# Gated cross-attention with a mixture of experts on one core: the start-up of the expert tiles reordered, two more tiles unrolled, and the last wait moved to SyncE

**Trace summary.** How to read it: one execution, slowest core, us unless ns; L and a number is a source line. 1 busy time by engine, 2 the same in 40 slices (tenths; PEclk the granted TensorE clock), 3 DMA queues, 4 the chain that set the end, 5 groups by cost and what they waited for, 6 DMA issues and landing times.

```text
span 712.2 us, 21586 instructions
## 1 busy us (share of the span) xinstructions
PE 684.3 (96%) x6793; PEld 619.9 (87%) x6794; DVE 478.2 (67%) x1246; ACT 339.7 (48%) x708; POOL 315.4 (44%) x420
## 2 busy tenths in 40 slices
PE   7899999999999997989999999999999999999992
PEld 6799999999999886878998998998989989989881
DVE  5787888887878866775575565665755656656551
ACT  4677777777677654333343342332433423324320
POOL 7324676777765647733232232332322323323323
PEclk9999999999999999999999999999999999999997
DMA  6244545455444553326332332333323323333322
GB/s 193 63 135 128 169 140 177 150 158 181 143 148 146 173 149 100 88 31 173 58 45 45 47 52 51 45 53 53 45 45 57 46 47 45 50 55 45 50 28 30
DMA packets 53087, 64.73 MB, mean 91 GB/s; under 512 B 4577, under 2 KB 48743, under 8 KB 52903
## 3 DMA queue, kind: packets, MB, share of 16 engines
q1 hardware_dynamic: 38479, 44.89, 21.1%
q0 software_dynamic: 14448, 19.06, 16.5%
q10 hardware_dynamic: 104, 0.04, 0.0%
HBM read 38.34 MB, written 25.54 MB: 90 GB/s over the span
## 4 chain that ended last, share of the span: by engine, by line
PE 54%; POOL 4%; issue 2%; DVE 2%; DMA 1%; DVEq 0%; POOLq 0%
PE banks L1514 26%; PE banks L1536 26%; PE banks L1526 2%; POOL routed L745 2%; POOL l_exp L728 1%; DMA out_dram<-prob_t,meta 1%; DVE prob L1141 0%; POOL out_dram L766 0%; DVE prob_t L1159 0%; POOL rstd L701 0%; DVE xn_t L1148 0%; DVE prob_t L1163 0%; POOL x_res L712 0%; DVE v_area L1143 0%; DVEq L600 0%
## 5 line engine op out<-in xcount | busy, mean ns | idle before, releaser
L868 ACT ACTIVATE stage<-banks,bias_t 128x256 f32<-128x256 f32 x312 | 131.0, 471 | 269.8 <-PE banks L1514 267.3
L1514 PE MATMUL banks<-xn_t,w_hi 128*128 128x256 f16 x1248 | 208.1, 274 | 2.8 <-DVE xn_t L1148 2.8
L766 POOL DMA_INDIRECT out_dram<-prob_t,meta x78 | 123.6, 1584 | 192.3 <-DVE prob_t L1163 177.2
L1514 PE MATMUL banks<-xn_t,w_lo 128*128 128x256 f16 x624 | 170.7, 274 | 0.0
L1536 PE MATMUL banks<-w_hi,v_area 128*128 x624 | 170.1, 273 | 0.0
L1536 PE MATMUL banks<-w_lo,prob 128*128 x624 | 170.1, 273 | 0.0
L1536 PE MATMUL banks<-w_hi,prob 128*128 x624 | 170.1, 273 | 0.0
L1514 PEld LDWEIGHTS banks<-xn_t,w_hi 128*128 x1248 | 122.3, 98 | 17.8 <-issue 3.3
L1143 DVE TENSOR_TENSOR v_area<-stage,prob 128x512 f16<-128x512 f32 x156 | 108.3, 694 | 5.4
L1159 DVE SCALAR_TENSOR_TENSOR prob_t<-banks,arena 128x256 f32<-128x256 f32 x78 | 32.8, 420 | 117.0 <-PE banks L1536 115.0
L745 POOL DMA_INDIRECT routed<-row,pos x64 | 70.9, 1108 | 27.9 <-issue 14.6
(11 more groups left out here) (215 smaller groups left out, 978.1 us busy)
## 6 DMA issues: line engine op xcount, KB each, us to landing
stage<-in_L_ffn_w_dram SPq DMA_DIRECT2D x32, 512.0 KB, 3.8
x_row<-routed SPq DMA_DIRECT2D x39, 265.0 KB, 2.8
x_in<-in_x_dram SPq DMA_DIRECT2D x16, 256.0 KB, 3.5
x_res<-in_x_dram SPq DMA_DIRECT2D x16, 256.0 KB, 4.0
out_dram<-x_res SPq DMA_DIRECT2D x16, 256.0 KB, 2.8
routed<-pad_rows SPq DMA_DIRECT2D x9, 265.0 KB, 4.0
out_dram<-prob_t,meta POOLq DMA_INDIRECT x78, 3.8
routed<-row,pos POOLq DMA_INDIRECT x64, 2.8
```

Source lines behind the costliest of these rows:

```text
L766: pool.indirect_dma_start(out[:, :], bass.IndirectOffsetOnAxis(ap=meta_of(j, pj)[:, b, E:E + 1].bitcast(U32), axis=0), y[:, pj, b], None, ...
L868: ins = act.activation(hid[:, c], H[:, q, c % PER * SLOTS:(c % PER + 1) * SLOTS], ACT.Gelu_apprx_tanh, bias=k.bias_t[:, bass.ds(e * HC + c ...
L1514: mm = pe.matmul(H[:, q, c % PER * SLOTS:(c % PER + 1) * SLOTS], w[:, bass.ds(e, 1), i, c * P:(c + 1) * P].rearrange("p a n -> p (a n)"), ...
```

**Timings so far.**

| what | value |
|---|---|
| median of 3 runs | 715.51 us (714.01 to 716.24) |
| the profiled execution | 714.06 us, span 712.2 us |
| TensorE (PE) busy | 684.3 us, 96% of the span |
| VectorE (DVE) busy | 478.2 us, 67% |
| ScalarE (ACT) busy | 339.7 us, 48% |
| GpSimd (POOL) busy | 315.4 us, 44% |
| chain that ended last | PE 54%, POOL 4%, issue 2%, DVE 2%, DMA 1% |
| scatter of a tile's half to the output, from issue to landing | 3.8 us (median of 78) |

**Computes.**

```python
x = x + tanh(g_xattn) * xattn(layernorm(x), ctx)        # 16 heads, 77 keys, softmax of |scores|
xf = layernorm(x)
probs = softmax(xf @ w_router); weights = top-2 of probs, 0 elsewhere
h = gelu(einsum('te,ieh->tih', xf, w1) + b1)             # all 8 experts
out = einsum('tih,ihe->tie', h, w2) + b2
x = x + tanh(g_ffn) * sum_i(out * weights)
```

**Modification.** In VectorE's order the low half of the fifth tile's rows (`low_rows(4)`) and the splits of tile 3 now follow the plan directly, ahead of the output of tile 1, and the output of tile 2 is in the straight code behind it. Tiles 4 and 5 get buffers of their own for weights and token numbers (in the tile `top`, which the attention no longer uses); GpSimd copies them around the scatter of tile 0. The wait of SyncE for the padding writes moves from the load of tile 7 to that of tile 10, and the wait for the plan from tile 5 to tile 6. The straight code reaches to tile 7, and the loop starts at 8. The waits for the last scatters move from GpSimd to SyncE.

```diff
-OWN_META = (2, 3)
+OWN_META = (2, 3, 4, 5)
...
-LOOP_TILES = range(6, MAX_TILES - 3 - (MAX_TILES - 3) % 2)
-FULL_TILES_LOADED = 7
+LOOP_TILES = range(8, MAX_TILES - 3 - (MAX_TILES - 3) % 2)
+FULL_TILES_LOADED = 10
...
-            if isinstance(tile, int) and tile == LOOP_TILES.start - 1:
+            if isinstance(tile, int) and tile == EARLY_TILES:
                 eng.wait_ge(plan, PLAN_OPS)
...
+        late_meta = top[:].rearrange("p i n -> p (i n)")[:, 0:2 * SB * (E + 1)].rearrange(
+            "p (j b n) -> p j b n", j=2, b=SB)
+
         def meta_of(j, pj):
-            return meta[:, j if isinstance(j, int) and j in OWN_META else pj]
+            if isinstance(j, int) and j in OWN_META:
+                return meta[:, j] if j < 4 else late_meta[:, j - 4]
+            return meta[:, pj]
...
             def _(sp):
...
                 tile_pipeline(sp, step, EARLY_TILES - 2)
+                for i in range(2):
+                    sp.wait_ge(added[i], 16 * SB * ((MAX_TILES + 1 - i) // 2))
...
             def _(pool):
...
                 copy_meta(3, 1, 1)
-                tile_pipeline(pool, step, 2)
-                for i in range(2):
-                    pool.wait_ge(added[i], 16 * SB * ((MAX_TILES + 1 - i) // 2))
+                copy_meta(4, 2, 0)
+                step(1, 0)
+                copy_meta(5, 2, 1)
+                tile_pipeline(pool, step, 3)
...
                 done(19)
                dve.tensor_scalar(k.row_of[:, EARLY_TILES:EARLY_TILES + NT], row_f[:], float(E * REGION), None, ALU.min)\
                     .then_inc(plan, 1)
+                low_rows(4)
+                for q in range(HID_BANKS):
+                    split_hidden(3, 1, q)
                 finish_rows(1, 0, 1)
-                tile_pipeline(dve, step, 3)
+                finish_rows(2, 1, 0)
+                tile_pipeline(dve, step, 4)
```

More of the change, by code:

```diff
@@ L463, in _ @@
                     mm.then_inc(k.v_done, 1)
-LOOP_TILES = range(6, MAX_TILES - 3 - (MAX_TILES - 3) % 2)
-FULL_TILES_LOADED = 7
-assert LOOP_TILES.start - 1 <= EARLY_TILES <= FULL_TILES_LOADED <= min(FULL_TILES, LOOP_TILES.start + 2)
+LOOP_TILES = range(8, MAX_TILES - 3 - (MAX_TILES - 3) % 2)
+FULL_TILES_LOADED = 10
+assert EARLY_TILES < LOOP_TILES.start and EARLY_TILES <= FULL_TILES_LOADED <= min(FULL_TILES, LOOP_TILES.start + 2)
 def tile_exists(tile):
@@ L558, in main_phase @@
         b2_b = k.arena[:, 0:E * D].rearrange("p (e d) -> p e d", e=E)
-        meta = sb("meta", [P, 2 + len(OWN_META), SB, E + 1])
+        meta = sb("meta", [P, 4, SB, E + 1])
         place = sb("place", [P, 2, E])
```

**Forecast.** The prediction took TensorE, busy 96% of the span, to bound the stage. It summed 715.5 - 2.2 (the hole) - 0.4 (the end) = 712.9 us, with a range of 711.4 to 714.8.

**After the run.** About level: a run takes 0.48% less time than it did.

The kernel after takes 711.63 us (median of 7 runs, 709.67 to 714.00), against 715.37 us for the kernel before (median of 7, 713.70 to 716.24). The ratio is 0.9952, with a 95% interval of 0.9934 to 0.9971: 0.3% to 0.7% faster, in the middle 3.4 us (0.0048 x 715.4).

A forecast was written before the change was run, and what follows sets the result against it.

The forecast's parts named there:

- The fifth tile's low half, moved ahead of an output and four splits, closes a hole of 2.2 us: TensorE's wait from 309.32 to 311.52 us, before tile 4's first layer, goes once VectorE's subtraction runs first: minus 2.2 us.
- The work that is overtaken opens no new hole: 1.6 us to spare at the sixth tile: VectorE finishes tile 5's low half at 318.8 us, and TensorE wants it at 320.4: 1.6 us to spare.
- The two unrolled tiles and the padding lie off TensorE's path: Unrolling two more tiles and moving the padding wait were given no term in the sum.
- The way to end slower: Scatters awaiting each other's landing, beside eight padding writes, delay tile 8's row load: some 4 us, 717.3 us; slower, chance 0.05.
- The end gives 0.4 us: After the last scatter lands near 707.4 us, 4.8 us follow; GpSimd no longer waiting there was allowed 0.4 us.

**Why the prediction was right.**

The main cause of the 3.4 us (715.37 to 711.63 us by medians, ratio 0.9952) is TensorE's hole in the start-up of the expert tiles, 2.2 us between the second layer of the third tile and the first layer of the fifth, which the new order on VectorE closed without opening another, given buffers of their own for two tiles; the second cause is the microsecond won at the end of the kernel. With the order and the buffers alone (padding and last waits as before) the kernel took 2.8 us less than before and TensorE had no idle time from 300 to 345 us; with the last waits moved alone it took 1.1 us less. (These differences, and the one below, come from the ratios to the runs of the kernel before taken beside them, median 715.12 us.)

- *The fifth tile's low half, moved ahead of an output and four splits, closes a hole of 2.2 us.* Right. It ran at 305.56 us, as soon as ScalarE had the high half, and TensorE went on without a pause at 309.58, where it had stood until 311.52. That hole was 2.2, 2.4 and 2.8 us in the three profiled executions that kept the old order.
- *The work that is overtaken opens no new hole: 1.6 us to spare at the sixth tile.* Right in the result, but by luck: the spare time was mis-sized, and 0.05 us was lost where 1.6 were to be spared. The sum gave each output 1.8 us, counted from the start of its first instruction, and left out what stands in front of that: VectorE idled 0.43 and 0.74 us ahead of the two outputs, as it had idled 0.99 us ahead of the first of them before the change. These are 1.2 of the missing 1.6 us. (It also came out of the splits of tile 3 0.4 us later than forecast and took 2.1 us for the second output instead of 1.8, while TensorE came only 0.25 us later, at 320.65 instead of 320.4.)
- *The two unrolled tiles and the padding lie off TensorE's path.* Right as far as it goes: the buffers, the longer straight code and the padding wait alone measured a ratio of 0.9997. But the sum gave the buffers no part in the gain, and they are its condition. With the order alone, on the old shared buffers, the kernel took 718.58 us, 3.9 us *more* than before: the scatter of tile 1 starts six microseconds later, the scatters wait for each other's landing, the copy out of the row buffer waits for them, and the row load of tile 6 for the copy. TensorE waited 3.12 us for those rows, and behind that wait ran at a lower clock. With the buffers, and the copies into them ahead of these scatters, the loads of tiles 6 and 7 wait for no scatter to land. By the trace the landing of the scatters held the copy up by 2.33 us, most of TensorE's 3.12; buffers without the earlier copies were not tried.
- *The way to end slower: the scatter chain makes tile 8's rows late, by 4 us.* (The 717.3 us given for it leave out the end's 0.4.) It didn't happen: tile 8's rows were turned at 347.95 us without a wait. The chain was the right one, and the order without the buffers showed it two tiles earlier.
- *The end gives 0.4 us.* The direction was right and the size too small: 1.0 us by the traces (from the issue of the last scatter to the end of the span 8.6 us before, 7.6 after). GpSimd's closing drain ended the kernel, and it began only after GpSimd's own wait for the last landing; with the wait on SyncE it begins seven microseconds earlier and ends 3.5 us behind the landing instead of 4.6. Why it ends sooner there was not tried.

The forecast was 712.9 us and the result 711.6, which is 0.2 us inside the lower end of the range. The sum was 2.6 us and 3.4 were measured; the end's term explains 0.6 of the difference, and the rest is inside the interval of the measurement. The hole's 2.2 us came from a single execution, the one of the three in which it was shortest.

**What to carry to other kernels.**

When an engine's order is changed to close a hole, follow the work that was put back to everything that it releases: here an output six microseconds later held up a scatter, a copy and a row load, and without buffers of their own the better order cost 3.9 us instead of winning 2.8. Give buffers to the tiles whose release is delayed before the order is changed, and expect nothing of the buffers by themselves. An estimate of spare time has to count what stands in front of each piece of work, not only the work: here 1.2 us of 1.6 went that way. At the end of a kernel, look at which engine's closing drain ends last, and leave the wait for the last transfers to an engine whose drain is short: SyncE's took 7 ns where GpSimd's took 4.4 us. Here that gave 1.0 us, though GpSimd's drain was still the last to end.

**What the runs showed of the hardware.**

- GpSimd's closing drain took 4,383 ns in each of the four runs that entered it after the scatters had landed. Entered while they were under way, it took 8.92 and 8.86 us and ended 3.5 and 3.6 us behind SyncE's last wait. Why it lasts so long was not tried.
- A wait of 3.12 us for rows cost TensorE more than itself. With the slower work behind it, 6.4 us were lost. The granted clock was 1.00 ahead of it and 0.70 in the 8 us behind it, and 48 matmuls took 7.59 us instead of 5.24: the first 20 or so started 0.21 us apart, the others 0.11, which are the two levels of 1.2 and 2.4 GHz. Through the hole of 2.20 us in the kernel before, the granted clock of the windows around it stayed at 1.00. The Trainium skill, "TensorE: Matmul & The Clock Gate", section "Part 1: The HAM clock gate (the "warmup" mystery)", has the same two levels, with the lower one for an engine that has been idle; the trace agrees.
